# Sparse expert layer on Trainium2: experts in pairs of token tiles, W1 stationary and split unit by unit

## The diff under test

The routing now places an expert's tiles in pairs, 24 units of two tiles with one expert, and 8 units of a single tile behind them. In the first layer the weights are stationary and the tokens move (256 columns for a pair, 128 for a single), so that the hidden values come out already transposed and the six transposes of a tile are gone. The 192 features are cut as 128 + 64: the second cut stacks copies of its 64 rows, so that each block of 128 hidden units takes five matmuls. W1 is not split as a whole after attention: ScalarE and VectorE split the 768 columns of the coming unit's expert in each unit, and ScalarE rounds the first two of its three blocks at the beginning of the unit. The bias b1 rides in two rows of the last block. ScalarE also scales the results. To feed the stacked cut, the layer's input is stored and gathered with 256 columns, the last 64 twice, and w1b holds its 64 rows twice.

```diff
+PAIRS = 24
+UNITS = PAIRS + TILES - 2 * PAIRS
+PAIR = 2 * MT
+FA = 128
+FB = DIM - FA
+XW = FA + 2 * FB
...
 # GpSimd
-            def low_w1(k):
-                gp.wait_ge(w1_high, k + 1)
-                gp.tensor_tensor(w1_piece(w1_lo, k), w1_piece(w1s, k), w1_piece(w1_hi, k), ALU.subtract).then_inc(w1_low, 1)
...
+                gp.dma_start(w1a[:, e, :], w1[e, 0:FA, :].rearrange("e p n -> p e n")).then_inc(w_in, 16)
+                for half in range(2):
+                    gp.dma_start(w1b[half * FB:(half + 1) * FB, e, :], w1[e, FA:DIM, :].rearrange("e p n -> p e n"))\
+                      .then_inc(w_in, 16)
...
+            for u in range(UNITS):
+                if u + 5 < UNITS:
+                    gather(u + 5)
+                add(u)
...
 # SyncE, per image
+                sp.dma_start(ffn_in[ds(number(it, c, TOK), TOK), DIM:XW].rearrange("(t p) c -> p t c", p=TP),
+                             ffn_x[s][:, :, FA:DIM]).then_inc(f_out[s], 16)
...
 # TensorE
+            def hidden(u, k):
+                s, w = u % 2, tokens_of(u)
+                if k == 0:
+                    pe.wait_ge(wu_high, 3 * u + 3)
+                    pe.wait_ge(wu_low, 2 * u + 2)
+                elif u >= 1:
+                    pe.wait_ge(htl_ready, 3 * (u - 1) + k + 1)
+                for j in range(2):
+                    cols = slice((2 * k + j) * 128, (2 * k + j + 1) * 128)
+                    bank = ps[:, k, j * PAIR:j * PAIR + w]
+                    pe.matmul(bank, wa_hi[s][:, cols], x_hi[s][:, 0, 0:w], start=True, stop=False)
+                    pe.matmul(bank, wa_lo[s][:, cols], x_hi[s][:, 0, 0:w], start=False, stop=False)
+                    pe.matmul(bank, wa_hi[s][:, cols], xa_lo[s][:, 0:w], start=False, stop=False)
+                    pe.matmul(bank, wb[s][:, cols], x_hi[s][:, 1, 0:w], start=False, stop=False)
+                    mm = pe.matmul(bank, wc[s][:, cols], xb_lo[s][0:FB + 33, 0:w], start=False, stop=True)
+                mm.then_inc(hid_done, 1)
...
+            for u in range(UNITS + 1):
+                for k in range(3):
+                    if u < UNITS:
+                        hidden(u, k)
+                    if k == 0 and u + 1 < UNITS:
+                        tile_in(u + 1)
+                    if k == 2 and u < UNITS:
+                        e[u % 2] = expert_of(u)
+                    if u >= 1:
+                        result(u - 1, e[(u - 1) % 2], k)
...
 # ScalarE
+            def weights(u, e, part):
+                s = u % 2
+                dst, src = ((wa_hi, w1a), (wb, w1b), (wc, w1c))[part]
+                act.activation(dst[s][:, :], src[:, :, :].rearrange("p e n -> p (e n)")[:, ds(e * DFF, DFF)], ACT.Copy)\
+                   .then_inc(wu_high, 1)
...
+            def hidden(u, k):
+                w = tokens_of(u)
+                act.wait_ge(hid_done, 3 * u + k + 1)
+                if u >= 1:
+                    act.wait_ge(ht_used, 3 * (u - 1) + k + 1)
+                act.activation(ht_hi[:, 2 * k:2 * k + 2, 0:w], ps[:, k, :].rearrange("p (j t) -> p j t", j=2)[:, :, 0:w],
+                               ACT.Relu).then_inc(hth_ready, 1)
...
+            for u in range(UNITS):
+                more = u + 1 < UNITS
+                if more:
+                    e = expert_of(u + 1)
+                    if u >= 1:
+                        act.wait_ge(hid_done, 3 * u)
+                    weights(u + 1, e, 0)
+                    weights(u + 1, e, 1)
+                hidden(u, 0)
+                if more:
+                    tile_in(u + 1)
+                if u >= 2:
+                    scaled(u - 2)
+                hidden(u, 1)
+                if more:
+                    weights(u + 1, e, 2)
+                hidden(u, 2)
...
 # VectorE
+            def weights_low(u, e, part):
+                s, cols = u % 2, ds(e * DFF, DFF)
+                dve.wait_ge(wu_high, 3 * u + part + 1)
+                if part == 0:
+                    dve.tensor_tensor(wa_lo[s][:, :], w1a[:, :, :].rearrange("p e n -> p (e n)")[:, cols], wa_hi[s][:, :],
+                                      ALU.subtract).then_inc(wu_low, 1)
+                else:
+                    dve.tensor_tensor(wb[s][FB:, :], w1b[FB:, :, :].rearrange("p e n -> p (e n)")[:, cols],
+                                      wb[s][FB:, :], ALU.subtract).then_inc(wu_low, 1)
...
+            for u in range(UNITS):
+                more = u + 1 < UNITS
+                if more:
+                    following = expert_of(u + 1)
+                    weights_low(u + 1, following, 0)
+                hidden_low(u, 0)
+                if more:
+                    input_low(u + 1)
+                    weights_low(u + 1, following, 1)
+                if u >= 1:
+                    last = expert_of(u - 1)
+                hidden_low(u, 1)
+                hidden_low(u, 2)
+                if u >= 1:
+                    result(u - 1, last)
```

The routing on VectorE gains the steps that place pairs and singles, among them four over all choices:

```diff
+            step(dve.tensor_tensor(rt_b[:, :, :], rt_a[:, :, :], bc(pair_rows[:, :], 1, te), ALU.is_ge))
+            step(dve.tensor_tensor(rt_b[:, :, :], rt_b[:, :, :], bc(jump[:, :], 1, te), ALU.mult))
+            step(dve.tensor_tensor(rt_a[:, :, :], rt_a[:, :, :], bc(base[:, :], 1, te), ALU.add))
+            step(dve.tensor_tensor(rt_a[:, :, :], rt_a[:, :, :], rt_b[:, :, :], ALU.add))
```

More of the change, by code:

```diff
@@ L72, in attention_moe_block @@
         gate = sb("gate", [CW, C2, EXP])
[L73 to L77, removed]
+        front = sb("front", [128, 5 * DIM + 5 * NT])
+        projw = front[0:CW + 1, 0:2 * DIM].rearrange("p (m n) -> p m n", m=C2)
+        oh1 = front[0:TP, 2 * DIM:2 * DIM + NT * EXP].rearrange("p (t e) -> p t e", e=EXP)
+        oh2 = front[0:TP, 2 * DIM + NT * EXP:2 * DIM + 2 * NT * EXP].rearrange("p (t e) -> p t e", e=EXP)
+        gap = front[0:TP, 2 * DIM + 2 * NT * EXP:2 * DIM + 2 * NT * EXP + NT]
+        zeros = front[0:DUMP, 4 * DIM + 5 * NT:5 * DIM + 5 * NT]
+        xe = [front[:, n * XW:(n + 1) * XW] for n in range(4)]
+        b1_hi = sb("b1_hi", [128, EXP * DFF // 128], f32r)
+        b1_raw = sb("b1_raw", [128, EXP * DFF // 128])
         ones = sb("ones", [TP, TP])
@@ L166, in attention_moe_block @@
         attention.close()
-        w1_hi = sb("w1_hi", [CW + 1, EXP, C2, DFF], f32r)
+        w1c = sb("w1c", [FB + 33, EXP, DFF])
+        wa_hi = [sb(f"wa_hi{s}", [FA, DFF], f32r) for s in range(2)]
+        wa_lo = [sb(f"wa_lo{s}", [FA, DFF], f32r) for s in range(2)]
+        wb = [sb(f"wb{s}", [2 * FB, DFF], f32r) for s in range(2)]
+        wc = [sb(f"wc{s}", [FB + 33, DFF], f32r) for s in range(2)]
         routing = ExitStack()
@@ L210, in attention_moe_block @@
         routing.close()
[L213 to L221, removed]
+        x_hi = [sb(f"x_hi{s}", [128, 2, PAIR], f32r) for s in range(2)]
+        xa_lo = [sb(f"xa_lo{s}", [FA, PAIR], f32r) for s in range(2)]
+        xb_lo = [sb(f"xb_lo{s}", [2 * FB, PAIR], f32r) for s in range(2)]
+        ht_hi = sb("ht_hi", [128, FCH, PAIR], f32r)
+        ht_lo = sb("ht_lo", [128, FCH, PAIR], f32r)
         b2s = sb("b2s", [MT, EXP, DIM])
-        yscaled = [sb(f"yscaled{s}", [MT, DIM]) for s in range(2)]
         ps = keep.enter_context(nc.psum_tensor("ps", [128, 8, 512], f32))
@@ L290, in attention_moe_block @@
         routed = sem("routed")
-        g_idx, s_idx = sem("g_idx"), sem("s_idx")
-        xe_in = [sem(f"xe_in{s}") for s in range(AHEAD)]
+        xe_in = [sem(f"xe_in{s}") for s in range(2)]
         xe_done = sem("xe_done")
@@ L351, in later, with tiles_of, tokens_of, tiles_before @@
             return not (isinstance(g, int) and g == 0)
[L354 to L370, removed]
+        def tiles_of(u):
+            return (2 * u, 2 * u + 1) if u < PAIRS else (u + PAIRS,)
+        def tokens_of(u):
+            return MT * len(tiles_of(u))
+        def tiles_before(u):
+            return 2 * min(u, PAIRS) + max(u - PAIRS, 0)
+        def in_slot(u):
+            return sum(len(tiles_of(v)) for v in range(u % 2, u + 1, 2))
         CI = C2 * IMG_GROUP
@@ L660, in add @@
[L660 to L673, removed]
@@ L675, in _, with gather, add @@
-            for k in range(1, 6):
-                low_w1(k)
+            def gather(u):
+                s = u % 2
+                if u >= 2:
+                    gp.wait_ge(xe_done, u - 1)
+                for n, t in enumerate(tiles_of(u)):
+                    gp.indirect_dma_start(out=xe[2 * s + n], out_offset=None, in_=ffn_in,
+                                          in_offset=bass.IndirectOffsetOnAxis(ap=slot_tok[:, t:t + 1], axis=0))\
+                      .then_inc(xe_in[s], 16)
+            def add(u):
+                s = u % 2
+                gp.wait_ge(ye_ready, tiles_before(u + 1))
+                if u >= 1:
+                    gp.wait_ge(added[1 - s], 16 * in_slot(u - 1))
+                for n, t in enumerate(tiles_of(u)):
+                    gp.indirect_dma_start(out=out, out_offset=bass.IndirectOffsetOnAxis(ap=slot_tok[:, t:t + 1], axis=0),
```

(151 more changed lines are left out.)

191 lines of the change are left out of this document (89 added, 102 removed).

## What the kernel has to compute

```python
# x: tokens after attention, [3136, 192]; E = 8 experts, K = 2 of them per token; hidden size 768
t = layernorm(x)
probs = softmax(t @ Wg)                        # Wg [192, 8]
topv, topi = top_k(probs, 2)
cw = topv / sum(topv)
for e in range(8):                             # the tokens that chose e
    h = relu(t[sel_e] @ W1[e] + b1[e])         # W1 [8, 192, 768]
    y = h @ W2[e] + b2[e]                      # W2 [8, 768, 192]
    out[sel_e] += cw * y
out += x
```

## Where the time went without the edit

| what | before |
|---|---|
| time, median of 3 | 754.12 us |
| the profiled execution's own time | 749.37 us |
| its span | 747.6 us |
| mean granted TensorE clock | 0.86 |
| TensorE matmul busy | 612.4 us (82%) |
| VectorE busy | 467.4 us (63%) |
| ScalarE busy | 332.1 us (44%) |
| GpSimd busy | 316.9 us (42%) |

### One profiled run, no edit

How to read it: one execution, slowest core, us unless ns; L and a number is a source line. 1 busy time by engine, 2 the same in 40 slices (tenths; PEclk the granted TensorE clock), 3 DMA queues, 4 the chain that set the end, 5 groups by cost and what they waited for, 6 DMA issues and landing times. The chain is left out here.

```text
span 747.6 us, 17243 instructions
## 1 busy us (share of the span) xinstructions
PE 612.4 (82%) x4732; PEld 552.5 (74%) x4733; DVE 467.4 (63%) x1289; ACT 332.1 (44%) x732; POOL 316.9 (42%) x522
## 2 busy tenths in 40 slices
PE   3899879639889999999860255999999999999991
PEld 2789779527777777777640154999999999999991
DVE  6766585615698898889569893455555555444441
ACT  4343433215566566656651431444444444444440
POOL 5300000000363354445448364466666666666652
PEclk9959778656999999999955555999999999999995
DMA  4659988995877888888310002122222222222221
GB/s 116 164 174 231 260 259 203 291 218 131 220 199 193 217 221 211 212 216 209 100 37 1 0 0 69 22 44 43 42 41 38 42 42 38 41 42 41 38 38 16
DMA packets 76018, 88.26 MB, mean 118 GB/s; under 512 B 5847, under 2 KB 69002, under 8 KB 75986
## 3 DMA queue, kind: packets, MB, share of 16 engines
q1 hardware_dynamic: 64306, 72.10, 37.1%
q0 software_dynamic: 11680, 15.76, 12.0%
HBM read 49.32 MB, written 38.22 MB: 117 GB/s over the span
## 5 line engine op out<-in xcount | busy, mean ns | idle before, releaser
L1059 ACT ACTIVATE probs<-ps 98x392 f32<-98x392 f32 x192 | 90.9, 492 | 92.6 <-PE ps L818 92.4
L1278 DVE TENSOR_REDUCE maxes<-ps 98x2 f32<-98x392 f32 x192 | 106.5, 560 | 38.9 <-PE ps L792 37.0
L671 POOL DMA_INDIRECT out<-yscaled,sidx x56 | 89.2, 1593 | 62.1 <-POOL sidx L665 31.8
L993 PE MATMUL ps<-w2s,ht_hi 128*128 x336 | 104.4, 372 | 2.2 <-DVE ht_lo L1517 1.7
L818 PE MATMUL ps<-qop,kop 106*98 106x196 f32 x384 | 81.7, 297 | 15.2 <-DMA qop<-mrow 14.9
L1138 ACT ACTIVATE ht_hi<-ps 128x384 fp32r<-128x384 f32 x112 | 48.8, 488 | 85.3 <-PE ps L980 85.3
L994 PE MATMUL ps<-w2s,ht_lo 128*128 x336 | 84.7, 252 | 0.0
L792 PE MATMUL ps<-kop,qop 104*98 104x196 f32 x384 | 76.5, 286 | 8.9 <-DMA kop<-k_ops 5.8
L1132 ACT ACTIVATE hid<-ps 128x384 f32<-128x384 f32 x112 | 54.9, 490 | 65.0 <-PE ps L969 65.0
L967 PE MATMUL ps<-w_hi,xe_hi 96*128 x224 | 81.3, 363 | 1.4 <-DVE xe_lo L1510 1.4
L818 PEld LDWEIGHTS ps<-qop,kop 106*98 106x98 f32 x384 | 54.0, 178 | 32.6 <-DMA qop<-mrow 15.3
(11 more groups left out here) (176 smaller groups left out, 1483.8 us busy)
## 6 DMA issues: line engine op xcount, KB each, us to landing
qop<-q_ops SPq DMA_DIRECT2D x32, 477.8 KB
kop<-k_ops SPq DMA_DIRECT2D x32, 220.5 KB
q_ops<-q_hi SPq DMA_DIRECT2D x16, 294.0 KB, 5.8
k_ops<-k_hi SPq DMA_DIRECT2D x16, 294.0 KB, 5.1
v_tiles<-vout SPq DMA_DIRECT2D x4, 1176.0 KB
vtile<-v_tiles SPq DMA_DIRECT2D x16, 294.0 KB
w_stage<-in_w SPq DMA_DIRECT2D x8, 576.0 KB, 6.4
w1s<-in_w POOLq DMA_DIRECT2D x8, 576.0 KB, 5.9
```

The source lines that it names most:

```text
L671: gp.indirect_dma_start(out=out, out_offset=bass.IndirectOffsetOnAxis(ap=sidx[s][:, 0:1], axis=0), in_=yscaled[s][:, :], in_offset=None, c ...
L993: pe.matmul(ps[:, 6 + s, 0:2 * DIM], ht_hi[:, j, :], w[:, ds(at, 2 * DIM)], start=(j == 0), stop=False)
L1059: act.activation(probs[:, (4 * s + h) % 8, :, :].rearrange("p n t -> p (n t)"), ps[0:TP, 2 + h % 2, 0:2 * TOK], ACT.Exp).then_inc(exp_done, 1)
L1278: dve.tensor_reduce(maxes[c % 2][:, :, h], ps[0:TP, h % 2, 0:2 * TOK].rearrange("p (n k) -> p n k", n=2), AX.X, ALU.max).then_inc(max_done, 1)
```

## On the chip

The edit saved 8.1% of the run time.

The changed kernel takes 693.11 us (median of four runs, 689.59 to 698.56) against 754.52 us for the kernel before: ratio 0.919, 95% interval 0.9125 to 0.9255. That is 61 us less, where 47 were forecast.

The account below looks back on a forecast made before the run. The prediction took TensorE to bound the expert tiles, with GpSimd's W1 remainders delaying the routing before them. It summed 754 - 40 + 5 - 20 + 4 + 2 + 2 = 707 us, range 692 to 725.

Parts of the forecast that it names:

- both main mechanisms: Expert tiles: a shorter TensorE stream, net 40 us less; before the routing: GpSimd's W1 remainders gone, minus 20 us.
- A pair 7.5 us and a single 5.3, against 4.70 a tile: Expert tiles on TensorE: 24 pairs save 45 us, eight singles lose 5 us, net 40 us less.
- TensorE bounds, and it never idles: Expert tiles after the routing, kernel before: TensorE sets the pace at 4.70 us a tile without idling.
- 5 us allowed for slips in the splitting: Expert units: ScalarE's and VectorE's weight splitting fits under 7.5 us a pair, VectorE closely; 5 us added for slips.
- The way in which the kernel would have ended at 777 us: Expert units: half of 4.3 us of splitting exposed in each of 32 units, making the kernel about 777 us.
- the forecast 35: Expert tiles: 40 us less from pairs and singles, with 5 us given back for slips in splitting.
- The routing, 20 us less work in the way and 4 us more steps, net 16: Up to and in the routing: GpSimd's W1 remainders gone, minus 20 us; some 15 small VectorE steps added, 4 us.
- One unit's splitting before the first matmul: Between routing and first expert matmul: one unit's weight splitting adds 2 us.
- The tail: After the last expert matmul: claimed to stay as it was, with no term in the sum.
- The 2 us for larger transfers in attention: During attention, where DMA share is already high: larger W1 and input transfers may cost 2 us.

## Review

### Why the prediction was right in the total and where its steps missed

The forecast was 707 us with a range of 692 to 725; measured were 693.11, inside the range near its lower end. The direction and both main mechanisms were right. One step was wrong (what bounded the expert tiles before), and terms were mis-sized with it. The misses add up more than they cancel: in the two profiled spans the expert tiles gave 13.3 us more than forecast, the routing 0.5 and attention 2.2, and the start and the tail took 3.4 us back.

**Main cause.** Of the 59.7 us between the profiled spans, 48.3 come from the expert tiles, whose first to last matmul took 271.7 us before and 223.4 after, and 16.5 from the routing; 3.2 more before the first matmul and 2.2 more behind the last are given back. The tiles are faster because two tiles of one expert share the first layer's stationary weights. With 12 pairs in place of 24 the kernel took 729.58 us, 36.5 more, 3.04 us a pair. By this I estimate the 24 pairs at about 24 x 3.04 = 73 us against singles; without them the change would come to about 766 us even with TensorE at its higher clock, more than before. Run with no pair at all, the kernel took 1024.94 us, because the clock then stayed at its lower level. A condition of the gain is that GpSimd's round got shorter too: at the 4.80 us a tile that it took before, I estimate a pair at 9.6 us, and 24 of them with the singles at about 272 us, as much as the expert tiles took before.

**A pair 7.5 us and a single 5.3, against 4.70 a tile: right.** Measured 7.45 and 5.26. A first-layer matmul for 256 columns starts 0.12 us after the one ahead, one for 128 columns 0.11 us. By these, 56 x 4.70 - 24 x 7.45 - 8 x 5.26 = 42.3 us are saved; the prediction had 40.

**"TensorE bounds, and it never idles": wrong in part.** TensorE was busy nearly throughout, but GpSimd was a second limit beside it: two index copies and two indirect transfers one after another, 4.80 us a round in the mean against TensorE's 4.70. TensorE took 4.70 us a tile only while the gathers' lead over it lasted, which shrank from 6.8 us at the sixth tile to 3.4 at the 36th, at 629 us, and 4.86 us a tile behind that; the chain of waits from 470 to 655 us ran for the greater part through GpSimd. With four of six hidden transposes taken away from the kernel before, it took 749.7 us against 748.2, nothing of the 25 us that TensorE's work alone would give. With GpSimd's index copies taken away instead, it took 745.4 us against 752.4, a tile 4.70 us to the end: this second limit had cost about 7 us beyond TensorE's pace, 3.4 of them between the first and the last expert matmul (268.3 us in place of 271.7). The sum had no such term, and a change on TensorE alone would have been forecast badly wrong. The changed kernel shortens both: GpSimd does its four transfers a pair in 6.9 us (gathers 1.3 us apart, adds 1.9 us apart) under TensorE's 7.45. What shortened GpSimd's round is not shown. Its code is now written out unit by unit where a loop counter gave the addresses before, and that was not tried alone. Only the index copies were: put back into the changed kernel, they left a pair at 7.45 us and cost at most a few us (696.68 against 693.11, with the ranges overlapping: 695.03 to 704.86 and 689.59 to 698.56).

**5 us allowed for slips in the splitting: not needed.** With the splitting left out from the third unit on, the matmuls of the expert tiles took 223.8 us against 223.4. VectorE at 78% and ScalarE at 71% fit under TensorE. The way in which the kernel would have ended at 777 us, half the splitting exposed, didn't occur. The difference between the forecast 35 and the measured 48.3 us is made of these 5 us, GpSimd's 3.4, the 2.3 us by which pairs and singles gave more, and 2.6 us at the two ends of the stretch.

**The routing, 20 us less work in the way and 4 us more steps, net 16: right, 16.5.** GpSimd's elementwise subtractions made VectorE's tiny steps long. Put back into the changed kernel alone, they stretched such steps from 0.17 to 1.7 us, the time from the last store of the layer's input to the end of the routing was 64.8 us again in place of 47.9, and the kernel took 705.2 us, 12 more. Left out of the kernel before, with ScalarE's rounding kept, they made that stretch 20.3 us shorter and the kernel 15 us faster (735.7 us against 750.9). The Trainium skill, "GPSIMD Engine Reference", section "1. Specifications", says that GpSimd shares its SBUF interfaces with VectorE and contends with VectorE instructions that run in a two-port mode or have two SBUF inputs; the trace agrees, since a two-operand step took 1.72 us there and a one-operand reduction beside it kept its 0.36 us. One step with a single operand took 0.97 us in place of 0.17; no run here shows why.

**Start, tail and attention.** One unit's splitting before the first matmul was put at 2 us and costs 3.2; the first matmul waits 2.55 us for the last remainder of the weights, which VectorE makes behind the input's. The tail was said to stay and grew by 2.2 us: at the end one indirect add waits for the last, 4.2 us apart, and with units of 5.26 us behind pairs a little backlog is left (the last add is issued 6.6 us behind the last matmul, 4.4 before). The 2 us for larger transfers in attention are not to be seen: its end lies at 390.5 us against 390.7, though single executions of the same code differ by more than that.

### What to carry to other kernels

An engine that is busy without a gap needn't be the only limit: follow the chain of waits through the stretch to find the others, and compare the round of every engine, the issuing one too, before a saving on the busy one is counted. Compare it late in the stretch as well as early: a lead in the inputs lets the faster engine run at its own rate for a while (here 4.70 us a tile to 629 us, 4.86 behind it). Put tokens that share stationary weights together until the moving side is long (here 256 columns cost 0.12 us where 128 cost 0.11), and keep GpSimd's elementwise work away from a chain of tiny VectorE steps. A mean rate read over one early window doesn't tell which of two engines bounds the whole.

### What the runs showed of the hardware that was not expected

TensorE's clock can stay low under a gapless stream. With all 56 tiles as singles of 128 columns, TensorE was busy 100% from 500 us on, and the granted clock stayed at 0.50 (1.2 GHz) to the end; the kernel took 1024.94 us. With 12 pairs of 256 columns first, the clock rose within the first pair, and 32 of the very same singles kept it at 1.00 (2.4 GHz), 5.26 us each instead of 9.94. The Trainium skill, "TensorE: Matmul & The Clock Gate", section "Part 1", says that the throttled state is the default and that activity releases it. The trace with pairs agrees, since the clock went from 0.50 to 1.00 once the expert matmuls ran; the trace of the singles alone does not, and the measurement decides. Why the clock stayed low there is open.

A copy followed by its indirect transfer on GpSimd stood 0.82 to 1.02 us apart in looped code and 0.27 us in straight-line code.
